# Normalising attended contexts on ScalarE instead of VectorE, with their transposes up to one step later

### What does this kernel compute?

```python
q = (x @ Wq).reshape(b, lq, H, DK).transpose(0, 2, 1, 3)            # 16 heads, 56 queries: 896 rows a batch element
kv = (y @ Wkv).reshape(b, lkv, 2, H, DK).transpose(2, 0, 3, 1, 4)
k, v = (kv[0], kv[1])
atten = jax.nn.softmax(jnp.einsum('bhid,bhjd->bhij', q, k) * SCALE, axis=-1)
res = jnp.einsum('bhij,bhjd->bhid', atten, v)
res = res.transpose(0, 2, 1, 3).reshape(b, lq, H * DK)
out = res @ Wproj + bproj
```

### What does the change do?

VectorE keeps the reciprocal of the denominators, now into one tile for each half. The multiplication moves to ScalarE: one `Copy` activation for each tile of 128 rows and 96 columns, with the reciprocal as its per-row scale, four for half 0 in step 23 and three for half 1 in step 0 of the next slot, each behind that step's exponentials. In odd slots the transposes `o0` and `o1` go from (0, 'a') and (1, 'a') to (1, 'a') and (1, 'b') on TensorE, and the copy of `o0` on ScalarE from step 0 to step 1; even slots keep theirs.

```diff
--- before.py
+++ after.py
@@ -176,7 +176,7 @@
         plo = [early(f"plo{i}", [KP, HW[0]], F16) for i in range(3)]
         mx = early("mx", [P, TILES, GROUPS])
         nmax = early("nmax", [P, TILES], F16)
-        rden = early("rden", [P, HALF_TILES[0]])
+        rden = [early(f"rden{g}", [P, HALF_TILES[0]]) for g in range(2)]
         on = [early(f"on{g}", [P, HALF_TILES[g], E]) for g in range(2)]
 
         early_space.close()
@@ -345,8 +345,8 @@
         assert all(sum(m) == NMAX and len(m) == CHUNKS for m in MAXIMA)
 
 
-        PE_STEPS = [{'o0': (1, 'b'), 'o1': (2, 'a'), 'c1': (0, 'a'), 'c2': (1, 'b'), 'xT': (3, 'b'), 'qkv': (4, 'a'), 'S0': (8, 'a'), 'S1': (11, 'b'), 'PT0': (14, 'a'), 'PT1': (15, 'a'), 'PV': (16, 'b'), 'aoT': (19, 'a'), 'y': (20, 'a'), 'c0': (23, 'a')}, {'o0': (0, 'a'), 'o1': (1, 'a'), 'c1': (0, 'b'), 'c2': (5, 'b'), 'x1T': (2, 'a'), 'q0': (3, 'a'), 'q1': (4, 'b'), 'q2': (6, 'a'), 'q3': (12, 'b'), 'c0': (18, 'b')}]
-        ACT_STEPS = [{'o0': 1, 'o1': 2, 'c1': 0, 'c2': 1, 'xT': 2, 'qkv': 4, 'exp': 12, 'cs': 14, 'PT0': 13, 'PT1': 15, 'aoT': 19, 'c0': 23}, {'o0': 0, 'o1': 1, 'c1': 4, 'c2': 5, 'x1T': 1, 'q0': 3, 'q1': 4, 'q2': 6, 'q3': 14, 'cs': 10, 'c0': 18}]
+        PE_STEPS = [{'o0': (1, 'b'), 'o1': (2, 'a'), 'c1': (0, 'a'), 'c2': (1, 'b'), 'xT': (3, 'b'), 'qkv': (4, 'a'), 'S0': (8, 'a'), 'S1': (11, 'b'), 'PT0': (14, 'a'), 'PT1': (15, 'a'), 'PV': (16, 'b'), 'aoT': (19, 'a'), 'y': (20, 'a'), 'c0': (23, 'a')}, {'o0': (1, 'a'), 'o1': (1, 'b'), 'c1': (0, 'b'), 'c2': (5, 'b'), 'x1T': (2, 'a'), 'q0': (3, 'a'), 'q1': (4, 'b'), 'q2': (6, 'a'), 'q3': (12, 'b'), 'c0': (18, 'b')}]
+        ACT_STEPS = [{'o0': 1, 'o1': 2, 'c1': 0, 'c2': 1, 'xT': 2, 'qkv': 4, 'exp': 12, 'cs': 14, 'PT0': 13, 'PT1': 15, 'aoT': 19, 'c0': 23}, {'o0': 1, 'o1': 1, 'c1': 4, 'c2': 5, 'x1T': 1, 'q0': 3, 'q1': 4, 'q2': 6, 'q3': 14, 'cs': 10, 'c0': 18}]
         DVE_STEPS = [{'stats1': 0, 'norm1': 0, 'qkv': 5, 'masks': 6, 'S0': 9, 'S1': 11, 'cs0': 21, 'cs1': 16, 'PV': 17, 'y': 22, 'norm2': 23}, {'x1T': 2, 'q0': 3, 'q1': 4, 'q2': 10, 'q3': 20, 'cs0': 12, 'cs1': 14}]
 
         def due(steps, b, place):
@@ -1127,6 +1127,14 @@
                 copy(qhi[b // 2 % 2][E:E + 1, b % 2, g * HW[0]:g * HW[0] + HW[g]],
                      MX16[g][0:1, 0:HW[g]]).then_inc(mxT_ready, 1)
 
+            def normalise(b, g):
+                o = ACC[g][:, :].rearrange("p (a k) -> p a k", k=P)
+                act.wait_ge(rden_ready, 2 * b + g + 1)
+                wait(act, oT_ready, 2 * b + g - 1)
+                for a in range(HALF_TILES[g]):
+                    ins = act.activation(on[g][:, a, :], o[:, a, 0:E], ACT.Copy, scale=rden[g][:, a:a + 1])
+                ins.then_inc(on_ready, 1)
+
             def half(b):
                 last = b == B - 1
                 for i in range(CHUNKS):
@@ -1134,6 +1142,10 @@
                         expo(b, i + 2)
                     elif not last:
                         expo(b + 1, i + 2 - CHUNKS)
+                    if i == CHUNKS - 1:
+                        normalise(b, 0)
+                    if i == 0 and b > 0:
+                        normalise(b - 1, 1)
                     for name, n in due(ACT_STEPS, b, i):
                         if name == "cs":
                             split_context(n)
@@ -1177,6 +1189,7 @@
             prep("c0", 1)
             for b in range(B):
                 half(b)
+            normalise(B - 1, 1)
             prep("o0", B - 1)
             prep("o1", B - 1)
 
@@ -1328,13 +1341,8 @@
                 n = HALF_TILES[g]
                 o = ACC[g][:, :].rearrange("p (a k) -> p a k", k=P)
                 dve.wait_ge(pv_done, CHUNKS * b + CHUNKS - 1 + g)
-                wait(dve, on_ready, 2 * b + g)
-                dve.reciprocal(rden[:, 0:n], o[:, 0:n, E]).then_inc(rden_ready, 1)
-                dve.wait_ge(rden_ready, 2 * b + g + 1)
-
-                wait(dve, oT_ready, 2 * b + g - 1)
-                dve.tensor_tensor(on[g][:, :, :], o[:, 0:n, 0:E], bc(rden[:, 0:n], [P, n, E], 2),
-                                  ALU.mult).then_inc(on_ready, 1)
+                wait(dve, on_ready, 2 * b + g - 1)
+                dve.reciprocal(rden[g][:, 0:n], o[:, 0:n, E]).then_inc(rden_ready, 1)
 
             def half(b):
                 last = b == B - 1
```

### What does the profiler show before the change?

The page is one execution under the profiler, slowest core; times in us unless marked ns, Lnnn a source line. Parts: engine busy times, 40 slices in busy tenths (PEclk is TensorE's granted clock), DMA queues, the critical chain, the costliest instruction groups (busy, mean ns, idle before and its releaser), DMA issues.

```text
span 735.3 us, 19373 instructions
## 1 busy us (share of the span) xinstructions
PE 708.6 (96%) x7844; PEld 533.4 (73%) x7844; DVE 600.2 (82%) x1288; ACT 527.2 (72%) x1060; POOL 42.6 (6%) x78
## 2 busy tenths in 40 slices
PE   8899999999999999999999999999999999997897
PEld 5546777777777777777777777777777777555596
DVE  5668979997999799979897989798979795239943
ACT  3528788878887888788879887988798878314231
POOL 1000000000000000000000000000020000112200
PEclk9979999999999999999999999999999999999999
DMA  6200081001000000000000000000000000100001
GB/s 161 83 4 30 2 247 47 2 2 34 32 2 2 33 32 3 2 34 33 1 2 34 34 1 2 34 34 2 1 2 2 2 2 2 32 1 0 2 1 27
DMA packets 9164, 18.40 MB, mean 25 GB/s; under 512 B 1003, under 2 KB 4595, under 8 KB 9076
## 3 DMA queue, kind: packets, MB, share of 16 engines
q1 hardware_dynamic: 8148, 17.00, 7.5%
q10 hardware_dynamic: 928, 0.15, 0.2%
HBM read 16.24 MB, written 0.46 MB: 23 GB/s over the span
## 4 chain that ended last, share of the span: by engine, by line
PE 64%; DVE 27%; ACT 3%; issue 2%; DMA 2%; POOL 0%; SPq 0%; DVEq 0%
DVE mx L1309 12%; DVE plo L1323 8%; PE bank L685 8%; PE bank L686 7%; PE bank L687 7%; PE bank L663 5%; PE bank L704 5%; PE bank L706 5%; PE bank L705 5%; PE bank L885 3%; PE bank L612 2%; PE bank L636 2%; DMA cf<-in_ctx 2%; PE bank L627 2%; PE bank L671 1%
## 5 line engine op out<-in xcount | busy, mean ns | idle before, releaser
L1121 ACT ACTIVATE prob<-bank 125x512 f32<-125x512 f32 (+1 forms) x384 | 209.8, 546 | 77.6 <-PE bank L687 74.7
L1323 DVE TENSOR_TENSOR plo<-prob,phi 125x512 f16<-125x512 f32 (+1 forms) x384 | 236.5, 621 | 32.8 <-ACT phi L1123 28.8
L1309 DVE TENSOR_REDUCE mx<-bank 128x1 f32<-128x500 f32 x336 | 217.6, 670 | 6.5 <-PE bank L663 6.1
L1123 ACT ACTIVATE phi<-bank 125x512 f16<-125x512 f32 (+1 forms) x384 | 209.3, 545 | 0.0
L704 PE MATMUL bank<-cs,phi 125*128 125x97 f16 x1344 | 205.5, 207 | 0.9 <-DVE plo L1323 0.9
L706 PE MATMUL bank<-cs,plo 125*128 125x97 f16 x1344 | 204.6, 206 | 0.0
L705 PE MATMUL bank<-cs,phi 125*128 125x96 f16 x1344 | 204.1, 206 | 0.0
L705 PEld LDWEIGHTS bank<-cs,phi 125*128 125x128 f16 x1344 | 130.7, 97 | 30.6
L704 PEld LDWEIGHTS bank<-cs,phi 125*128 125x128 f16 x1344 | 129.9, 97 | 29.0 <-DVE plo L1323 11.6
L685 PE MATMUL bank<-qhi,cT 97*125 97x512 f16 (+1 forms) x384 | 140.4, 366 | 0.7 <-ACT qhi L1047 0.5
L686 PE MATMUL bank<-qlo,cT 96*125 96x512 f16 (+1 forms) x384 | 135.9, 354 | 0.0
(11 more groups left out here) (234 smaller groups left out, 870.8 us busy)
## 6 DMA issues: line engine op xcount, KB each, us to landing
cf<-in_ctx SPq DMA_DIRECT2D x16, 562.5 KB
fc<-in_L_ffn_fc2s SPq DMA_DIRECT2D x1, 2048.0 KB, 19.8
wkv<-in_L_xattn_Wkv SPq DMA_DIRECT2D x2, 384.0 KB, 10.5
wq<-in_L_xattn_Wq SPq DMA_DIRECT2D x1, 512.0 KB, 5.2
wproj<-in_L_xattn_Wproj SPq DMA_DIRECT2D x1, 512.0 KB, 15.4
x1p<-x SPq DMA_DIRECT2D x2, 224.0 KB
out<-res SPq DMA_DIRECT2D x2, 224.0 KB, 2.7
xin<-in_x SPq DMA_DIRECT2D x1, 224.0 KB
```

Source lines behind the costliest of these rows:

```text
L1121: act.activation(prob[i % 3][:, 0:HW[g]], src, ACT.Exp).then_inc(prob_ready, 1)
L1123: act.activation(phi[i % 3][:, 0:HW[g]], src, ACT.Exp).then_inc(phi_ready, 1)
L1309: dve.tensor_reduce(mx[:, j // GROUPS, j % GROUPS:j % GROUPS + 1], mx_bank(b, j)[:, 0:GW], X, ALU.max).then_inc(mx_done, 1)
L1323: dve.tensor_tensor(plo[i % 3][:, 0:HW[g]], prob[i % 3][:, 0:HW[g]], phi[i % 3][:, 0:HW[g]], ALU.subtract).then_inc(plo_ready, 1)
```

### How fast was the old version?

| | |
|---|---|
| median of 3 runs | 736.96 us (736.6 to 744.43) |
| profiled execution | 737.01 us, span 735.3 us |
| granted TensorE clock, mean | 0.991 |
| TensorE busy | 708.6 us (96%) |
| VectorE busy | 600.2 us (82%) |
| ScalarE busy | 527.2 us (72%) |
| GpSimd busy | 42.6 us (6%) |
| chain that ended last | PE 64%, DVE 27%, ACT 3% of the span |

### What did the forecast say?

The prediction took ScalarE, nearly full at the turns between slots, as the bound and counted VectorE's relief as nothing: fifteen turns at about 0.45 us give 7 us, 737 + 7 = 744 us, range 733 to 757 us.

### What happened to the run time?

New time over old: 1.031, so slower.

The kernel with the change takes 761.92 us, against 737.7 us for the kernel before in the same session: a ratio of 1.031, 95% interval [1.027, 1.035]. Its profiled span is 759.8 us, 24.5 us more than before (735.3 us). It is clearly slower, and outside the range that was given.

What follows compares the result with a forecast made beforehand.

Steps and rivals of the forecast that it cites:

- Where the limit is: At the turn between slots, 384 to 396 us: ScalarE busy 10.96 of 12.00 us, next to nothing left; VectorE busy 8.67.
- The relief of VectorE is worth nothing: At the turns: 32 multiplications of about 0.51 us, 16 us in all, leave VectorE where it has slack; counted as nothing.
- The way to the faster side: Stretch limited by VectorE: TensorE enters some 0.5 us earlier every turn, giving 730 us; chance of over 1% faster 0.12.
- The time that a scaling holds ScalarE: ScalarE at a turn: about 0.14 us each in a row, 0.65 us for four and 0.5 us for three tiles.
- a bad case: ScalarE at the turns: one scaling holds it 0.2 us, 0.4 us more a turn, about 750 us.
- What of it reaches the span at a turn into an even slot: TensorE stalls about 0.25 us for an accumulator and another 0.3 us at transposes needing the bank of cT's copy.
- What of it reaches the span at a turn into an odd slot: At the other kind of turn the later transposes hide most, and some 0.3 to 0.4 us is left.

### Why was the prediction wrong?

The main cause of the 24 us: the seven small scalings, moved to ScalarE, hold ScalarE 1.56 us at every turn from one slot to the next, where it has almost no idle time and where TensorE waits in order for what ScalarE delivers, so what they hold it beyond that little idle time goes onto the span. The losses of a turn below are measured between two executions of one ScalarE instruction that comes once a slot (the copy of the first half's row maxima). With only the scalings moved and the transposes at their old steps, the kernel lost 1.5 us at each turn into an odd slot and 1.1 us at each turn into an even one, 18.5 us over seven pairs of turns. The later transposes added 0.5 us at each turn into an odd slot, which makes 2.0 and 1.1 us.

Point by point:

- **Where the limit is: right.** It was said that ScalarE, busy 10.96 of 12.00 us at the turn, has next to nothing left there. With the kernel before given only useless work of the same kind on ScalarE, that nobody waits for, the kernel took 764.4 us against 738.45 us.
- **The relief of VectorE is worth nothing: right.** With the multiplications taken away and given to nobody the kernel took 737.3 us, ratio 0.997 [0.994, 1.000], and 0.5 us less between its first and last slot. The way to the faster side, VectorE's relief carried into the stretch that it limits, was not there: with the relief and without, VectorE stood 0.56 us at the start of that stretch for ScalarE's copy of the query projections, at the same time in the slot within 0.01 us.
- **The time that a scaling holds ScalarE: too small, for a term left out.** It was put at 0.14 us by carrying the exponentials of 512 and 384 columns down to 96 and taking off their overlap. It is 0.22 us: four held 0.89 us and three 0.67 us, 1.56 us a turn and not 1.15 us. Carrying down was not the fault: unscaled copies of 384 and 288 columns held 0.37 and 0.29 us, that is 0.08 us for each 96 columns and 0.05 us left over, or 0.13 us for 96 columns. The Trainium skill, "Perfetto Trace Analysis", section "Optimizing Scalar/DVE Operations", says that these engines pay an overhead for each instruction, about 51 ns for ScalarE on PSUM, and that grouping helps once the engine is saturated; the 0.05 us of the unscaled copies agrees. What the sum lacked is, by these intervals, the per-row scale, though no run took it away alone: instructions of 128 columns with a per-row operand held ScalarE 0.25 us and one without 0.17 us, and a scaling has 0.09 us more than 0.13 us, about 0.65 us of the 1.56 us a turn. The 0.2 us had been named as a bad case (750 us), and it alone would not have given 762 us.
- **What of it reaches the span at a turn into an even slot: too small.** A stall of 0.25 us and one of 0.3 us were added up, 0.55 us. It is 1.1 us. With one unscaled copy for each half in place of the scalings (0.66 us held) 0.2 us were lost, with the seven scalings (1.56 us held) 1.1 us, and with the useless work (1.85 us held) 1.3 us. So about 0.46 us fit into idle time and nearly all of the rest arrives. Put in the predicted 1.15 us and the turn would have lost 0.7 us. Part of the difference lies in a sum: the first four scalings were put at 0.65 us behind 0.19 us of idle time, which leaves 0.46 us of delay for the exponential and not 0.3 us.
- **What of it reaches the span at a turn into an odd slot: the step that failed most.** It was said that the later transposes hide most and 0.3 to 0.4 us are left. It is 2.0 us, and over seven such turns this step alone missed some 12 us of the 24 us. With the transposes at their old steps there is hardly any idle time: 0.66 us held lost 0.6 us and 1.56 us held lost 1.5 us. And the later transposes hide nothing. Alone, with VectorE still multiplying, they cost 1.2 us at each of these turns and took the kernel to 748.21 us, ratio 1.014 [1.012, 1.017]. Where the transposes of the first half had stood, TensorE had to wait for VectorE's low part anyway (0.28 us idle after they left, and the next instructions started no earlier), so moving them away freed nothing; in the new place they stand ahead of the next scores, and those of the second half wait 0.61 us for the first half's copy. That copy stands in ScalarE's order behind a pair of exponentials, and both halves share one bank.
- **The two parts overlap.** At a turn into an odd slot 1.5 us (scalings alone) and 1.2 us (steps alone) do not add up to 2.7 us but to 2.0 us. With one unscaled copy for each half in place of the scalings, the turn into an odd slot lost 1.2 us with the new steps, just what they cost alone, and 0.6 us with the old ones.

The sum of the prediction was 15 turns at 0.45 us. Measured are seven pairs of turns at 3.1 us, 21.9 us of the 24.5 us by which the span grew. Of the rest 1.2 us lie behind, with the last turn, and 1.4 us ahead of the first turn: 0.9 us in the first slot, where the granted clock from 53.0 to 58.7 us was 0.50 against 1.00 in the kernel before, and 0.5 us earlier, whose cause stays open. With the scalings moved and the transposes at their old steps the first slot lost nothing.

The strongest rival explanation, that the accumulators are freed later and TensorE waits for `on` before the first weighing, fits the trace of the changed kernel: its matmuls stood 3.9 us for `on`, and the weight loads ahead of them 8.1 us, mostly at the same moments. Yet with VectorE freeing the accumulators as before and ScalarE merely busy for 1.85 us instead of 1.56 us, a turn lost 1.8 and 1.3 us against 1.5 and 1.1 us with the scalings at the old steps, and TensorE's wait stood at the context transposes instead, 1.08 us for a copy that ScalarE gave late. The wait named in a trace is the last link; ScalarE's order was the cause in both.

### What carries over to other kernels?

Before work is moved to an engine with a lower mean busy share, look at the stretch where it will land, and count the time that the new instructions hold the engine against its idle time there: beyond it expect the whole of it on the span. Price a small instruction by the interval between starts in a row of instructions with the same operands: carrying a long one down gave the columns and the instruction rightly here, and missed some 0.09 us for the per-row scale. And a step moved later in an in-order queue frees nothing if its old place was a wait; look at what will stand behind it in the new place, and whether it shares a bank with the next.

### What did the runs show of the hardware?

- A ScalarE `Copy` of 128x96 with a per-row scale has a duration of 0.37 us in the profile but holds the engine 0.22 us in a row when it reads f32 from PSUM (four in 0.89 us). The Trainium skill, "ScalarE: Activation LUTs", section "Rules for kernel authors", gives about 0.3 us an instruction with a per-row bias and 0.83 ns an element; the estimate from it, 0.38 us, agrees with the duration and is not what the engine is held.
- The same shape in float16 from SBUF to SBUF held it 0.265 us (four in 1.06 us), although it moved half the bytes. Source, destination and type all differ, so which of them it is stays open.
- A per-row operand cost about as much as 96 columns (an estimate, as no run changed it alone): instructions of 128 columns from PSUM held ScalarE 0.25 us with a per-row bias (function `Identity`) and 0.17 us without one (`Copy`), and a scaling of 96 columns 0.22 us where unscaled copies (0.37 us for 384 columns, 0.29 us for 288) make it 0.13 us.
- 384 columns in one unscaled instruction held ScalarE 0.37 us, and in four scaled ones 0.89 us. Of the 0.52 us between them the four per-row scales are about 0.36 us and the three instructions more 0.15 us; this is an estimate from the intervals above.
